# Limiting the scores of the last attention after the maximum instead of before it

### What does this kernel compute?

```python
att = jnp.einsum('bnqd,bnkd->bnqk', q, k)          # 32 x 32 scores a token
att = jnp.nan_to_num(att)                          # limits to +-FLT_MAX
att = jax.nn.softmax(att.astype(jnp.float32), axis=-1)
att6 = att.reshape(b, n, 2, H, 2, H)
att2 = att6[:, :, 0, :, 0, :] - lam * att6[:, :, 1, :, 1, :]
out = jnp.einsum('bnah,bhnd->bnad', att2, v)
out = _rmsnorm(out) * (1.0 - LAMBDA_INIT)
```

### What does the change do?

The pass over all scores that limits them on both sides goes. The maxima are taken of the unlimited scores, and only they (32 a token) are limited. The lower limit of the scores is applied in the instruction that subtracts the maxima. The upper limit is applied to the difference: ScalarE forms relu(-difference) and then exp of its negative, so a difference over zero counts as zero. From the second tile on, the unlimited maxima are put in PSUM bank 3, for which VectorE waits for `a_f3_b`.

```diff
@@ VectorE, constants of the stage
+                tops = ps[3][:, 32 + H * H:64 + H * H]
@@ VectorE, weights(k)
                     did(tt(scores, scores, two(8), ALU.add), f"v_a3_s{k}")
                     own()
-                    did(v.tensor_scalar(scores, scores, FLT_MAX, -FLT_MAX, ALU.min, ALU.max))
-                    own()
-                    did(v.tensor_reduce(s3[:, :], square(scores), AX.X, ALU.max))
-                    own()
-                    did(tt(sq(e), square(scores), s3[:, :].unsqueeze(2).to_broadcast([P, 32, 32]), ALU.subtract), f"v_a3_d{k}")
+
+                    if k:
+                        wait_for(v, "a_f3_b")
+                    m = tops if k else s3[:, :]
+                    did(v.tensor_reduce(m, square(scores), AX.X, ALU.max))
+                    own()
+                    did(v.tensor_scalar(s3[:, :], m, FLT_MAX, -FLT_MAX, ALU.min, ALU.max))
+                    own()
+                    did(v.scalar_tensor_tensor(sq(e), square(scores), -FLT_MAX, s3[:, :].unsqueeze(2).to_broadcast([P, 32, 32]),
+                                               ALU.max, ALU.subtract), f"v_a3_d{k}")
@@ ScalarE, weights(k)
-                    did(fn(B[:, e:e + 2, :], B[:, e:e + 2, :], ACT.Exp), f"a_a3_e{k}")
+                    did(fn(B[:, e:e + 2, :], B[:, e:e + 2, :], ACT.Relu, scale=-1.0))
+                    own()
+                    did(fn(B[:, e:e + 2, :], B[:, e:e + 2, :], ACT.Exp, scale=-1.0), f"a_a3_e{k}")
```

### What does the profiler show before the change?

One profiled execution on the slowest core, in us unless ns is written; L12 is line 12 of the kernel. 1 busy time (PEld: TensorE's weight loads), 2 busy tenths in 40 slices (PEclk: granted clock), 3 DMA queues, 4 the chain that ended last, 5 costly groups with the idle time before them and its releaser, 6 DMA issues. The chain is left out here.

```text
span 9434.6 us, 128268 instructions
## 1 busy us (share of the span) xinstructions
PE 7355.3 (78%) x50772; PEld 3341.1 (35%) x50964; DVE 5658.5 (60%) x7314; ACT 4141.2 (44%) x7813; POOL 2018.3 (21%) x2182
## 2 busy tenths in 40 slices
PE   5778777787777877778777787877877777787777
PEld 2333333343333433334333343333333333333333
DVE  4574665746657466573755747557475574755647
ACT  3434444344443444444444444444444543445434
POOL 1131221312113031130311313113131130312203
PEclk8888888888888888888888888888888888888889
DMA  2110011100111001110010100101101011010110
GB/s 58 15 25 10 16 19 15 25 10 16 19 24 17 9 16 21 21 17 9 17 23 20 18 10 15 25 17 18 15 11 25 17 18 15 15 20 17 19 15 18
DMA packets 154615, 172.31 MB, mean 18 GB/s; under 512 B 27992, under 2 KB 151064, under 8 KB 151416
## 3 DMA queue, kind: packets, MB, share of 16 engines
q1 hardware_dynamic: 153976, 163.55, 9.6%
HBM read 47.42 MB, written 4.19 MB: 5 GB/s over the span
## 5 line engine op out<-in xcount | busy, mean ns | idle before, releaser
L1600 ACT ACTIVATE B<-psum 128x512 f32<-128x512 f32 (+3 forms) x4096 | 1878.4, 519 | 1943.1 <-PE psum L562 705.2
L1041 DVE TENSOR_REDUCE neg_maxes<-psum 128x2 f32<-128x1024 f32 (+3 forms) x2048 | 1995.8, 1020 | 925.0 <-PE psum L525 421.4
L461 PE MATMUL psum<-B,wall 128*128 128x512 f32 (+3 forms) x4264 | 1672.1, 540 | 812.9 <-POOL B L2008 314.5
L461 PEld LDWEIGHTS psum<-B,wall 128*128 128x128 f32 (+1 forms) x4264 | 790.6, 233 | 1482.8 <-issue 563.7
L587 PE MATMUL psum<-B,V 128*18 128x512 f32 (+3 forms) x8192 | 1024.8, 575 | 16.9 <-ACT B L1600 16.9
L1968 POOL TENSOR_TENSOR B<-B 128x512 f32<-128x512 f32 x512 | 645.2, 1268 | 1005.6 <-DVE B L1363 1005.6
L1921 POOL CAST peak_parts<-peakT 16x128 bf16<-16x128 f32 x256 | 71.6, 280 | 3488.6 <-DVE peakT L1052 3488.6
L560 PE MATMUL psum<-Q,K 51*128 51x512 bf16 (+3 forms) x2048 | 544.9, 331 | 64.2 <-ACT B L1600 36.9
L461 PE MATMUL psum<-B,Q 128*128 128x512 f32 x1024 | 562.0, 677 | 36.8 <-DVE wT L1409 36.8
L522 PE MATMUL psum<-K,Q 48*128 48x128 bf16 (+3 forms) x2048 | 441.6, 344 | 179.5 <-DVE neg_maxes L1041 91.8
L1031 DVE TENSOR_TENSOR B<-B 128x512 f32<-128x512 f32 x128 | 88.1, 689 | 687.3 <-ACT B L1613 687.3
(11 more groups left out here) (342 smaller groups left out, 12467.0 us busy)
## 6 DMA issues: line engine op xcount, KB each, us to landing
Q<-qp SPq DMA_DIRECT2D x588, 64.0 KB
K<-kp SPq DMA_DIRECT2D x588, 64.0 KB
Q<-in_w SPq DMA_DIRECT2D x16, 2048.0 KB, 7.3
Q<-B SPq DMA_DIRECT2D x192, 64.0 KB
Q<-peak_parts SPq DMA_DIRECT2D x768, 4.0 KB
K<-B SPq DMA_DIRECT2D x96, 64.0 KB
K<-pair SPq DMA_DIRECT2D x96, 64.0 KB
N<-in_x SPq DMA_DIRECT2D x17, 256.0 KB, 3.3
```

Source lines behind the costliest of these rows:

```text
L461: return te.matmul(dst, lhsT, rhs, start=first, stop=last)
L1041: v.tensor_reduce(neg_maxes[:, :].rearrange("p (g f x) -> p g f x", g=GROUPS, f=2)[:, g, :, k], ring(n)[:, :, 0:w], AX.X, ALU.max, negate= ...
L1600: fn(prob[:, u % 2, j, lo:T], second_bank(m)[:, lo:T], ACT.Exp).then_inc(exped, 1)
```

### How fast was the old version?

| | before |
|---|---|
| runs | 9407.58, 9452.29, 9455.68 us |
| median | 9452.29 us |
| profiled execution | 9436.42 us, span 9434.6 us |
| DVE busy | 5658.5 us (60%) |
| ACT busy | 4141.2 us (44%) |
| PE busy | 7355.3 us (78%) |
| POOL busy | 2018.3 us (21%) |

### Faster or slower?

The kernel now needs 0.64% less time.

| | before | changed |
|---|---|---|
| median | 9446.62 us (9407.58 to 9470.09, 20 runs) | 9387.42 us (9347.35 to 9440.76, 20 runs) |
| ratio of the two | | 0.9936, 95% interval 0.9922 to 0.9950 |
| span of the profiled execution | 9434.6 us | 9386.6 us |
| VectorE busy | 5658.5 us | 5600.8 us |
| ScalarE busy | 4141.2 us | 4211.5 us |

The change makes the kernel 59 us faster, 0.6%; the interval of the ratio allows 47 to 74 us. VectorE is busy 58 us less, ScalarE 70 us more.

The account below looks back on a forecast made before the run. The prediction took VectorE to bound the kernel where the change acts: 0.95 us a pass, times four, 3.8 us, less 0.2 us, is 3.6 us in 16 batches, 58 us; hence 9390 us, range 9355 to 9430 us.

Parts of the forecast that it names:

- VectorE bounds the stage: Last attention: four VectorE instructions over 1024 scores stand back to back, 0.1 us idle in four passes; later work awaits `mixture(3)`.
- The wide pass: Last attention, each pass: one limit over 128x1024 in PSUM removed, 1.232 us and a gap of 0.03 us.
- The new form of the difference: Last attention: the difference becomes a scalar_tensor_tensor, 0 to 0.06 us more, from 482 ns against 422 ns at 256 elements.
- The small limit: Last attention, each pass: added limit over the 32 maxima, 0.28 us with its gap, judged from a 16-element row of 0.243 us.
- The wait of tile 1: Pass 1: maxima going to bank 3 wait for the other branch's four rectifiers, ending at 596.93; some 0.2 us given back.
- the rectifier on ScalarE is free: ScalarE gets a second 1.06 us instruction per pass, but idles 4.58 us before the next exponent.
- The way to the other side: Pass 0's extra rectifier delays the next branch's rectifiers and PE; maxima wait over 4 us, about 9470 us; slower 0.03.
- the tail: After the passes: waits for PE's products of pass 2, which hang on the same VectorE chain and move with it.
- The likeliest time: Whole kernel: 9390 us, put slightly below the plain difference because runs of before lie 48 us apart, median near the top.
- The sum, 3.6 us a batch: Each of 16 batches: 3.8 us gained in four passes less 0.2 us of waiting; 58 us, 0.6%.

### Why was the prediction right, and where its terms were off?

The main cause of the measured outcome, 9387.42 us against 9446.62 us: VectorE's chain in the last attention became 3.43 us shorter in each of 16 batches, because the pass of 1.23 us over 1024 scores went from each of four tiles and pieces came that together are about a third as long: the small limit over the 32 maxima and one wait (per batch 3 times 0.22 us, 0.76 us and 0.16 us against 5.04 us). Call the stage the time from the start of the last sum of the first tile, tile 0, to the start of the last reduction over 1024 products of the batch. It took 53.96 us before and 50.53 us after, alike in all batches to 0.05 us; in 16 batches that is 54.9 us beside the 59 us measured. With that pass alone taken out of the kernel before, the stage became 48.95 us long, 5.01 us or four passes less; with the pass put back into the changed kernel it became 56.03 us. That the stage became shorter for this reason is shown. That nearly all of the shortening arrived in the total is in part luck, as the last two points say.

- That VectorE bounds the stage was right: what left its chain left the stage, to a few hundredths of a microsecond.
- The wide pass at 1.26 us with its gap was right (5.01 us for four).
- The new form of the difference was allowed 0 to 0.06 us; it cost none, 1224 ns in both forms. The 60 ns between the two forms at 256 elements came with other operands and did not carry over.
- The small limit was put at 0.28 us with its gap in every tile. It took 0.22 us in the three tiles where it reads PSUM and 0.76 us in tile 0. This was the mis-sized term: 0.48 us in each batch, 8 us in all, since in tile 0 it works from SBUF into SBUF and stands until GpSimd's product ends. With all maxima in SBUF it took 0.73 us in the three tiles with GpSimd in its products, and 0.18 us in the fourth.
- The wait of tile 1 for the other branch's four rectifiers was put at 0.2 us and measured 0.16 us, but the size is luck. The prediction let the maxima of tile 1 come due 0.95 us earlier, just ahead of the end of the rectifiers. They came only 0.50 us earlier, as the small limit of tile 0 took longer, and by then the rectifiers had ended, 0.25 us before the sum that the maxima follow. The gap of 0.19 us instead of 0.03 us is tied to this wait: it is gone with the wait left out, and also in the kernel with the wide pass put back, where the maxima come 1.6 us after the rectifiers' end. What holds VectorE when both have just ended no run shows.
- That the rectifier on ScalarE is free was right: without it the kernel took 9387.01 us, with it 9387.42 us. The way to the other side, the rectifier of tile 0 holding back the other branch, did not come about; its rectifiers still started 6.83 us after tile 0's last sum. The room was 1.22 us of waiting, measured with the rectifier left out: 0.72 us that ScalarE waited before, and 0.50 us because the difference of tile 0 came earlier. The added rectifier took 1.08 us of it and left 0.14 us.
- That the tail would move with VectorE's chain was right: the ScalarE instruction that waits for TensorE's products of tile 2 started 54.53 us after the last sum of tile 0 before, and 50.97 us after it in the changed kernel.
- The likeliest time was put 4 us below the plain difference because three runs of the kernel before had their median, 9452.29 us, near their top. The median of 20 runs was 9446.62 us, 6 us lower, so this was right.
- The sum, 3.6 us a batch, came out as 3.43 us.
- What the prediction left out is the rest of the batch, from the end of one stage to the start of the next. It took it as unchanged, and between before and changed that held as far as can be told: 59 us measured less 55 us in the stages leaves 4 us, and the interval of 0.9922 to 0.9950 allows 47 to 74 us for the whole. It did not hold for the kernels around. With the pass alone taken out, the kernel took 9288.37 us, 156 us less, of which 80 us are the stage; with the maxima all in SBUF it took 9354.22 us, faster than the changed kernel although its stage was 0.88 us longer; with the pass put back it took 9421.14 us, faster than before although its stage was 2.07 us longer. In the profiled executions of these three the untouched rest of a batch had 134 to 135 us at TensorE's half clock, against 144 us before and 145 us in the changed kernel. That the forecast of the total came within 3 us of the median thus rests on the two kernels being alike in this respect, which the prediction had no ground for.
- Nor does the stage add to the batch as the sum assumes. In all six kernels the time from one stage's start to the next lies within 0.4 us of one of six evenly spaced values, 573.4 to 590.5 us. The commonest was 580.3 us before and 576.8 us in the changed kernel, 3.4 us less, which is the distance between two neighbouring values and happens to be the 3.43 us of the stage. A stage 0.88 us longer than the changed kernel's left it at 576.8 us; one 5.01 us shorter than that of before brought it to 573.4 us, 6.8 us less.

Left open: why the batches keep to these lengths, and why a stage of 48.95, 51.41 or 56.03 us goes with fewer of the long stretches at half clock (0 or 1 of 15 rests) than one of 50.53 or 53.96 us (7 and 8). The kernels differ in when their pieces of work come, and nothing run here varies that alone.

### What carries over to other kernels?

Where one engine runs a stretch nearly without idle time, the change of that stretch can be summed from the durations of its instructions, and work added to an engine that waits there is free as long as it fits its waits: here 1.08 us of work went into a wait of 1.22 us. The change of the total can't be summed so. Here the stage repeated within 0.05 us, while the same untouched program around it varied by over 10 us a batch, more than the 3.43 us that the change brought, and a stage 0.88 us longer came with a kernel 33 us faster. So measure such a change on its stretch, batch by batch, beside the total, and look whether whole batches take any length or only a few. A small VectorE instruction from SBUF into SBUF next to a GpSimd product is not small: the limit over 32 maxima took 0.73 us there, and 0.19 us with its input in PSUM.

### What did the runs show of the hardware?

The small limit over 32 maxima, from SBUF into SBUF, took 0.18 us with GpSimd idle, 0.73 us in the tiles with a GpSimd product under way, and 1.33 us where that product had 1.29 us still to run (590.57 to 591.86 us, with the wide pass put back). Over the changed kernel and the two with the maxima in SBUF or the pass back there are 80 such limits with a product under way, and each ended 0.03 to 0.04 us after its product. With its input in PSUM the limit took 0.19 us beside a product too, 32 times in the changed kernel. The two-operand instruction of line 1160, all in SBUF, is also delayed, in the changed kernel without any experiment (duration in ns, lowest/median/highest), beside line 1156, which has one operand in PSUM:

```profile
L1160 DVE TENSOR_TENSOR N<-N x17: 691/2094/2097, 64.4 to 9341.4; 128x512 f32<-128x512 f32 x17
```

```profile
L1156 DVE TENSOR_TENSOR N<-N,psum x17: 686/687/689, 59.5 to 9328.6; 128x512 f32<-128x512 f32 x17
```

Line 1160 takes 691 ns at its shortest and 2094 ns in the median, where GpSimd is in its half of the value products (626.16 to 628.80 us in the first batch, the instruction 627.26 to 629.36 us); the line with an operand in PSUM stays at 686 to 689 ns. The Trainium skill, "SBUF — State Buffer", section "SBUF: two separate sides", states that VectorE and GpSimd share a port pair that one of them holds for a whole instruction, VectorE with two SBUF inputs or in a two-port mode, and that the other fully blocks. The durations here agree; the small limit has one SBUF input, so of the two conditions only the mode can apply to it, and no run here shows the mode. The reductions from SBUF took 1.22 us with a GpSimd product beside them too, as at 597.06 us in the changed kernel, with products from 595.99 to 597.90 us and from 597.98 us on.

TensorE's clock differed over the same work. In one and the same execution the untouched rest of a batch took 526.3 us with 133 us at half clock (1.2 GHz), or 533.5 us with 154 us. How often the longer kind came differed between kernels with stages of 48.95 to 56.03 us ahead of it: the long stretch at half clock stood in 0 to 8 of 15 rests. The lengths of whole batches fell on six values that all kernels share, from 573.4 to 590.5 us.
